# Second attention's queries and projection as plain fp32 matmuls

**Profiler page.** The page is one execution under the profiler, slowest core; times in us unless marked ns, Lnnn a source line. Parts: engine busy times, 40 slices in busy tenths (PEclk is TensorE's granted clock), DMA queues, the critical chain, the costliest instruction groups (busy, mean ns, idle before and its releaser), DMA issues.

```text
span 171.3 us, 2656 instructions; the slowest of 8 cores (165.8 to 171.3 us)
## 1 busy us (share of the span) xinstructions
PE 143.2 (84%) x924; PEld 119.7 (70%) x924; DVE 118.1 (69%) x235; ACT 99.2 (58%) x232; POOL 72.2 (42%) x104
## 2 busy tenths in 40 slices
PE   7699679698999989999908879669998999999522
PEld 7488457487998677788705478558887889998311
DVE  5428879976664617495399836797998977444992
ACT  3206989646784569980732725675939567424901
POOL 2389649987350540000550003096898275310000
PEclk9969999855557999999996999987999999999985
DMA  3889920000000499896000000000000000000001
GB/s 92 230 270 356 342 100 0 2 2 4 0 0 0 170 304 348 283 352 264 0 0 0 2 0 0 0 4 0 2 0 4 0 0 0 4 0 0 0 0 61
DMA packets 2576, 13.69 MB, mean 80 GB/s; under 512 B 635, under 2 KB 1412, under 8 KB 2052
## 3 DMA queue, kind: packets, MB, share of 16 engines
q1 hardware_dynamic: 2564, 13.53, 24.0%
HBM read 13.27 MB, written 0.26 MB: 79 GB/s over the span
## 4 chain that ended last, share of the span: by engine, by line
PE 32%; DVE 26%; DMA 19%; ACT 9%; POOL 7%; issue 5%; SPq 1%; DVEq 0%; ACTq 0%; POOLq 0%
DMA vis_qo<-in_vis 15%; DVE gated_raw L1447 6%; PE bank L1287 6%; PE bank L376 5%; DVE gated_weights L1453 4%; DMA front<-in_front 4%; POOL blocks L686 3%; PE bank L549 3%; PE bank L1273 3%; DVE w_room L1404 3%; ACT vision_probs L1323 2%; ACT blocks L665 2%; PE bank L1241 2%; PE bank L595 2%; PE bank L467 2%
## 5 line engine op out<-in xcount | busy, mean ns | idle before, releaser
L1175 POOL TENSOR_TENSOR wq_low<-vis_qo,wq_high 128x512 fp32r<-128x512 f32 x8 | 12.7, 1593 | 34.1 <-ACT wq_high L1169 34.1
L1323 ACT ACTIVATE vision_probs<-bank,vision_top 128x128 f32<-128x128 f32 x32 | 11.4, 381 | 9.8 <-DVE vision_top L1355 9.6
L376 PE MATMUL bank<-ones 128*128 128x128 f32 x100 | 14.9, 306 | 1.0 <-DVE ones L771 1.0
L549 PE MATMUL bank<-q_t,blocks 128*128 128x128 f32 x64 | 14.3, 362 | 1.3 <-ACT q_t L650 1.3
L376 PEld LDWEIGHTS bank<-ones 128*128 128x128 f32 x100 | 14.0, 220 | 1.8 <-DVE ones L771 1.0
L369 POOL TENSOR_TENSOR ln_rstd<-ln_var,minus_half 128x2 f32<-128x2 f32 x4 | 2.8, 706 | 25.7 <-DVE ln_var L359 25.7
L549 PEld LDWEIGHTS bank<-q_t,blocks 128*128 128x128 f32 x64 | 12.4, 269 | 1.6 <-ACT q_t L650 1.6
L846 DVE TENSOR_REDUCE top<-bank 128x4 f32<-128x512 f32 x16 | 10.6, 684 | 4.0 <-PE bank L527 4.0
L1345 POOL TENSOR_TENSOR vision_probs<-vision_probs,vision_den 128x512 f32<-128x512 f32 x8 | 9.4, 1170 | 7.7 <-DVE vision_den L1363 7.7
L765 POOL TENSOR_TENSOR probs_lo<-probs,probs_hi 128x512 f16<-128x512 f32 x8 | 9.8, 1233 | 6.4 <-ACT probs_hi L637 6.4
L636 ACT ACTIVATE probs<-bank 128x512 f32<-128x512 f32 x16 | 9.8, 612 | 3.8 <-PE bank L549 3.2
(11 more groups left out here) (221 smaller groups left out, 411.6 us busy)
## 6 DMA issues: line engine op xcount, KB each, us to landing
vis_qo<-in_vis SPq DMA_DIRECT2D x1, 4096.0 KB, 25.9
gated_raw<-in_gated SPq DMA_DIRECT2D x1, 3072.0 KB, 13.1
moe<-in_moe SPq DMA_DIRECT2D x1, 2816.0 KB, 17.7
vis<-in_vis SPq DMA_DIRECT2D x1, 1024.0 KB, 8.5
front<-in_front SPq DMA_DIRECT2D x3, 256.0 KB, 6.1
moe<-in_moe SPq DMA_DIRECT2D x1, 392.0 KB, 9.5
rows<-in_rows SPq DMA_DIRECT2D x1, 388.0 KB, 7.5
x<-in_x SPq DMA_DIRECT2D x1, 256.0 KB, 3.2
```

The lines of the kernel that those rows point to most:

```text
L376: last = pe.matmul(o[:, 0:P], t.ones[:], t.ones[:], start=True, stop=True)
L549: last = pe.matmul(o[:, r * P:(r + 1) * P], t.rope_blocks[g][:, gu, r, :], self.qt[b][:, u, :], start=True, stop=True)
L1175: pool.tensor_tensor(self.part(name, "low", g), self.whole(name, g), self.part(name, "high", g).bitcast(F32), ALU.subtract)\
L1323: last = act.activation(self.pr[g % self.NP][:, n, :], ps[("s1", g)][:, n * P:(n + 1) * P], ACT.Exp, scale=SCALE1, bias=self.top[:, g, n:n ...
```

**Timings so far.**

| what | value |
|---|---|
| time, median of 3 runs | 173.47 us (173.25 to 174.52) |
| profiled execution, its own time | 173.06 us |
| its span, slowest core (core 0) | 171.3 us (all cores 165.8 to 171.3) |
| busy: TensorE, VectorE, ScalarE, GpSimd | 143.2, 118.1, 99.2, 72.2 us |
| first matmul of the queries starts | 100.73 us |
| last matmul of the projection ends | 151.77 us |
| load of Wq and Wo (4,096 KB), issue to landing | 25.9 us |
| load of the gated weights (3,072 KB), issue to landing | 13.1 us |
| TensorE busy, 104 to 120 us and 130 to 152 us | 12.75 of 16.0, 21.75 of 22.0 us |

**Computes.**

```python
x = x + _L0_xattn_ref(_layernorm(x), ...)   # rotary attention, 32 heads
x = x + _L0_ffn_ref(_layernorm(x), ...)     # experts
# second attention: 16 heads of 128, 8 key/value heads
h = _layernorm(x)
q = (h @ Wq)                  # 256 -> 2048
k, v = ctx @ Wk, ctx @ Wv     # 128 -> 1024 each
attn = softmax(where(mask, q @ k.T / sqrt(128), -inf))
x = x + (attn @ v) @ Wo       # 2048 -> 256
x = x + gated(_layernorm(x))  # weights cast to e4m3
```

**Change tried.** The queries and the projection become plain fp32 matmuls on the loaded weights, on x and on the mixed values, without halves. The copies and subtractions that made the halves go, with their buffers. Wq and Wo are loaded by two transfers with a semaphore each. The chunks of the gated weights are ordered anew: three at the end of the experts instead of four, one ahead of the pipeline's first step, and four at steps 1, 3, 6 and 8 instead of 0, 2, 4 and 6.

```diff
@@ program, loads @@
-            load(t.vis_qo[:], a["vis"][:, wq_at:], "wq_wo_loaded")
+            for name in ("wq", "wo"):
+                at, n = VIS[name]
+                load(t.vis_qo[:, at - wq_at:at - wq_at + n], a["vis"][:, at:at + n], f"vision_{name}_loaded")
@@ Experts.activate @@
-        for i in range(chunks.EARLY):
-            if i < VIS_PARTS:
-                vis.high(act, "wq", i)
+        for i in range(chunks.N):
+            chunks.scale(act, i)
+        for i in range(chunks.N, chunks.EARLY):
             chunks.scale(act, i)
@@ VisionAttention @@
-        self.xt = {part: sb(f"xt2_{part}", [P, DK * T], F32R) for part in ("high", "low")}
+        self.xt = sb("xt2", [P, DK * T], F32)
...
-    def high(self, act, name, g):
...
-        act.activation(self.part(name, "high", g), self.whole(name, g), ACT.Copy).then_inc(sem(name + "_high"), 1)
-
-    def low(self, pool, name, g):
...
-        pool.tensor_tensor(self.part(name, "low", g), self.whole(name, g), self.part(name, "high", g).bitcast(F32), ALU.subtract)\
-            .then_inc(sem(name + "_low"), 1)
@@ multiply @@
-        pe.wait_ge(sem("xt2_high"), 1)
+        pe.wait_ge(sem("vision_wq_loaded"), 16)
+        ps.wait_emptied(pe, ("xt2",))
@@ queries @@
-            for w, x in PART_PAIRS:
...
-                for k in range(DK):
-                    last = pe.matmul(o[:, r * T:(r + 1) * T], self.part("wq", w, g)[:, k, r * P:(r + 1) * P], self.xt[x][:, k * T:(k + 1) * T],
-                                     start=(w, x) == PART_PAIRS[0] and k == 0, stop=(w, x) == PART_PAIRS[-1] and k == DK - 1)
+            for k in range(DK):
+                last = pe.matmul(o[:, r * T:(r + 1) * T], self.weight("wq", k * H1 + REP * g + r, P), self.xt[:, k * T:(k + 1) * T],
+                                 start=k == 0, stop=k == DK - 1)
@@ project @@
-        pe.wait_ge(self.t.sem("wo_low"), g + 1)
+        if g == 0:
+            pe.wait_ge(self.t.sem("vision_wo_loaded"), 16)
...
-                for w, z in PART_PAIRS:
-                    last = pe.matmul(o[:, 0:D], self.zt[z][g % self.NT][:, at:at + P], self.part("wo", w, g)[:, r, :],
...
+                last = pe.matmul(o[:, 0:D], self.zt[g % self.NT][:, at:at + P], self.weight("wo", g * REP + r, D),
+                                 start=g == 0 and r == 0, stop=g == KV1 - 1 and r == REP - 1, skip_group_check=True)
@@ activate @@
+        chunks.scale(act, chunks.EARLY)
         ps.wait_filled(act, ("xt2",))
-        act.activation(self.xt["high"][:], ps[("xt2",)][:], ACT.Copy).then_inc(sem("xt2_high"), 1)
+        ps.empty(act.activation(self.xt[:], ps[("xt2",)][:], ACT.Copy), ("xt2",))
         for s in range(KV1 + self.LAG):
-            if VIS_PARTS <= s + 2 < KV1:
-                self.high(act, "wq", s + 2)
-            if 0 <= s - self.TURN < KV1:
-                self.high(act, "wo", s - self.TURN)
...
-                act.activation(self.zt["high"][g % self.NT][:], ps[("z1", g)][:], ACT.Copy).then_inc(sem("z1_high"), 1)
+                ps.empty(act.activation(self.zt[g % self.NT][:], ps[("z1", g)][:], ACT.Copy), ("z1", g))
...
-            for i in chunks.at_step(s + 1) + (chunks.at_step(0) if s == 0 else []):
+            for i in chunks.at_step(s + 1):
                 chunks.scale(act, i)
@@ pool: prepare() goes; only the multiplication of the probabilities stays @@
-    def prepare(self, pool):
-
-        for g in range(VIS_PARTS):
-            self.low(pool, "wq", g)
...
@@ vector @@
-        dve.wait_ge(sem("xt2_high"), 1)
-        ps.empty(dve.tensor_tensor(self.xt["low"][:], ps[("xt2",)][:], self.xt["high"][:].bitcast(F32), ALU.subtract), ("xt2",))
+        chunks.sum(dve, chunks.EARLY)
+        chunks.round(dve, chunks.EARLY)
...
-            if 0 <= s - self.MIX < KV1:
-                g = s - self.MIX
-                dve.wait_ge(sem("z1_high"), g + 1)
-                ps.empty(dve.tensor_tensor(self.zt["low"][g % self.NT][:], ps[("z1", g)][:], self.zt["high"][g % self.NT][:].bitcast(F32),
-                                           ALU.subtract), ("z1", g))
@@ GatedWeights @@
-    STEPS = (0, 2, 4, 6)
-    EARLY = CHUNKS - len(STEPS)
+    STEPS = (1, 3, 6, 8)
+    EARLY = CHUNKS - 1 - len(STEPS)
...
-        return [self.EARLY + self.STEPS.index(s)] if s in self.STEPS else []
+        return [self.EARLY + 1 + self.STEPS.index(s)] if s in self.STEPS else []
```

More of the change, by code:

```diff
@@ L65 @@
 BIG = 1e30
-PART_PAIRS = (("high", "high"), ("low", "high"), ("high", "low"))
-VIS_PARTS = 3
 F = 1024
@@ L202, in program @@
     t.front = sb("front", [P, FRONT_COLS], F32)
-    with ExitStack() as stack:
-        t.vis_parts = {(name, part): [stack.enter_context(nc.sbuf_tensor(f"{name}_{part}{i}", [P, DK * REP * P], F32R)) for i in range(VIS_PARTS)]
-                       for name in ("wq", "wo") for part in ("high", "low")}
     t.moe = sb("moe", [P, MOE_COLS], F32)
@@ L298, in _ @@
             vis.keys_out(act)
-            moe.activate(act, chunks, vis)
+            moe.activate(act, chunks)
             vis.values_out(act)
@@ L309, in _ @@
             moe.pool(pool)
-            vis.prepare(pool)
             vis.pool(pool)
@@ L996, in spread_gates, with activate @@
                 ps.fill(last, ("wide", e // 2))
-    def activate(self, act, chunks, vis):
+    def activate(self, act, chunks):
         t, ps, sem = self.t, self.t.ps, self.t.sem
@@ L1141, in __init__ @@
         self.pt = [sb(f"attention_t{i}", [P, NB * REP * P], F32) for i in range(self.NT)]
-        self.zt = {part: [sb(f"vision_mixed_t_{part}{i}", [P, NB * REP * P], F32R) for i in range(self.NT)] for part in ("high", "low")}
+        self.zt = [sb(f"vision_mixed_t{i}", [P, NB * REP * P], F32) for i in range(self.NT)]
         self.top, self.den = sb("vision_top", [P, KV1, NB * REP], F32), sb("vision_den", [P, KV1, NB * REP], F32)
@@ L1148, in weight @@
         return self.t.vis[:, at:at + width] if at < first else self.t.vis_qo[:, at - first:at - first + width]
[L1150 to L1157, removed]
-    def high(self, act, name, g):
[L1161 to L1168, removed]
-        act.activation(self.part(name, "high", g), self.whole(name, g), ACT.Copy).then_inc(sem(name + "_high"), 1)
-    def low(self, pool, name, g):
-        sem = self.t.sem
-        pool.wait_ge(sem(name + "_high"), g + 1)
-        pool.tensor_tensor(self.part(name, "low", g), self.whole(name, g), self.part(name, "high", g).bitcast(F32), ALU.subtract)\
-            .then_inc(sem(name + "_low"), 1)
     def keys(self, pe):
@@ L1234, in queries @@
         o = ps.claim(pe, ("q1", g))
-        pe.wait_ge(t.sem("wq_low"), g + 1)
         for r in range(REP):
-            for w, x in PART_PAIRS:
-                if g == 0 and x == "low":
-                    ps.wait_emptied(pe, ("xt2",))
-                for k in range(DK):
-                    last = pe.matmul(o[:, r * T:(r + 1) * T], self.part("wq", w, g)[:, k, r * P:(r + 1) * P], self.xt[x][:, k * T:(k + 1) * T],
-                                     start=(w, x) == PART_PAIRS[0] and k == 0, stop=(w, x) == PART_PAIRS[-1] and k == DK - 1)
+            for k in range(DK):
+                last = pe.matmul(o[:, r * T:(r + 1) * T], self.weight("wq", k * H1 + REP * g + r, P), self.xt[:, k * T:(k + 1) * T],
+                                 start=k == 0, stop=k == DK - 1)
         ps.fill(last, ("q1", g))
@@ L1285, in project @@
                 at = (b * REP + r) * P
-                for w, z in PART_PAIRS:
-                    last = pe.matmul(o[:, 0:D], self.zt[z][g % self.NT][:, at:at + P], self.part("wo", w, g)[:, r, :],
-                                     start=g == 0 and r == 0 and (w, z) == PART_PAIRS[0],
-                                     stop=g == KV1 - 1 and r == REP - 1 and (w, z) == PART_PAIRS[-1], skip_group_check=True)
+                last = pe.matmul(o[:, 0:D], self.zt[g % self.NT][:, at:at + P], self.weight("wo", g * REP + r, D),
+                                 start=g == 0 and r == 0, stop=g == KV1 - 1 and r == REP - 1, skip_group_check=True)
             if g == KV1 - 1:
@@ L1337, in pool @@
         inverse_root(pool, self.t, 3)
[L1338 to L1348, removed]
+        for g in range(KV1):
+            pool.wait_ge(sem("den1_ready"), g + 1)
+            p = self.pr[g % self.NP]
+            pool.tensor_tensor(p[:], p[:], self.den[:, g, :].unsqueeze(2).to_broadcast([P, NB * REP, P]), ALU.mult)\
+                .then_inc(sem("attention_ready"), 1)
     def maxima(self, dve, g):
```

**Estimate beforehand.** The prediction took the kernel, where the change acts, as bound first by a wait and then by TensorE. From 173.5 us it took 6.2 for the earlier queries and 0.3 for the loop: 167.0 us, range 164.8 to 169.5.

**After the run.** Run time went down by 4.6%.

The kernel with the change takes 0.954 of the time before (95% interval 0.947 to 0.961): against 174.0 us, median of four runs, that is 166.0 us. The profile of the changed kernel is of its 180.9 us execution, so what follows is read from core 4, whose clock was not lowered (span 162.1 us, mean granted clock 0.912), and is set against core 4 before (span 171.1 us, 0.875), unless a row is named.

A forecast was written before the change was run, and what follows sets the result against it.

The forecast's parts named there:

- The wait for the weights: Ahead of the early chunks: VectorE's 4.56 us wait for ScalarE's first scaled chunk goes, so chunks start at 79.35 us.
- The early chunks: End of the experts: chunks cost about 2.5 us each without GpSimd; additions of x begin about 9 us earlier.
- What arrives of it: Between additions and queries: value matmuls, table load and scale intervene; queries start at about 94.5 instead of 100.7, gaining 6.2.
- The price of plain fp32: Queries and projection on TensorE: four fp32 matmuls take 1.73 us, 0.64 more per group, 5.1 in all.
- The loop: Second attention's loop: 51.0 us becomes about 49.4 of work and 1.3 of stalls, 50.7: even, or 0.3 less.
- The way to slower: Another wait keeps the queries' start, the loop keeps its stalls and pays 5.1: 178.6 us; slower by over 1% 0.03.

**Why the prediction was right.**

The forecast was 167.0 us, range 164.8 to 169.5; the kernel took 166.0. The main cause of the measured outcome is that the second attention's queries start earlier: counted from the same point in the experts, 25.15 us before on the core that set the time and 18.71 after, so 6.4 us (7.1 on core 4), with 1.6 us more from the attention's loop (50.75 and 49.15). They start earlier because VectorE no longer idles 4.56 us ahead of the early chunks of the gated weights, no longer shares that time with GpSimd's subtractions, and has one chunk less ahead of the additions of x.

- **The wait for the weights.** The forecast took ScalarE's wait for the load of Wq and Wo, which left VectorE idle for 4.56 us ahead of its chunks, as the first thing to go. It went. With the chunks scaled ahead of the high halves as the only edit to the kernel before, the time fell by 1.6%, 2.7 us; put back into the changed kernel, the wait costs 1.4%. It is a third of the gain.
- **The early chunks.** The forecast had 2.5 us for each chunk without GpSimd beside it, and additions about 9 us earlier. A chunk took 2.45 us, and the additions start 9.0 us earlier from the common start on the core that the forecast was read from (20.5 and 11.5 us). The parts add up: about 4.6 us for the wait, 2.4 for the first chunk, which took 4.83 us beside GpSimd, 2.45 for the chunk moved away, less 0.4 in which the additions now wait for TensorE. That GpSimd's subtractions slow the chunks is shown: three such subtractions, which feed nothing, put into the changed kernel with the old order of the chunks, brought the passes from 0.96 to 1.68 us, the additions 2.3 us later and the queries 2.9.
- **What arrives of it.** The forecast kept 6.2 of the 9 us, because value matmuls, a table load and a newly placed scale come between additions and queries. Measured are 6.4 of 9.0; the distance from additions to queries grew from 4.6 to 7.2 us. The last 1.15 us ahead of the queries TensorE stands, for ScalarE's copy of x behind the table load and the scale. So this step was right in mechanism and size.
- **The price of plain fp32.** The forecast read it from the mix, two fp32 products of 256 columns in 0.86, and put four at 1.73. Queries and projection cost 1.73 a group, to the digit. The Trainium skill, "FP8 and Floating Point Precision", section "TensorE Precision Notes", says that true fp32 goes through the array in 4 passes. The trace is in line with it: 0.43 us for 256 columns, 3.7 times the 1.42 / 12 = 0.118 of an fp32r product.
- **The loop.** The forecast had 49.4 us of work and 1.3 of stalls, 50.7 in all. The work came as forecast, TensorE was busy 49.56 us, but the stalls were 0.04 us. This is the term that was mis-sized: 0.3 us of gain forecast for the loop, 1.6 measured. It is why the time came out 1.0 under the forecast, and not the start of the queries, where 6.2 were forecast and 6.4 measured; that the sum began from 173.5 us, with 174.0 measured beside the changed kernel, hides 0.5 us of it. The forecast put all that the loop before spent beyond 44.3 us of products down to stalls behind VectorE and GpSimd. TensorE was idle for only 3.9 us of it (busy 47.22 of 51.10); in the other 2.9 us it was busy for longer than the forecast counted, in part at a lowered clock: 0.83 from 112 to 116 us and 0.75 from 116 to 120, right behind 4 us in which TensorE was busy for 1.85. The clock's share alone is not shown: the kernel before with the new order of the chunks had it at 1.00 throughout the loop, was still busy for 46.66 us and took 50.0, 0.8 less. In the changed loop it stayed at 1.00 too. What made TensorE wait stays open in part: all 16 of GpSimd's subtractions, put into a kernel with plain products, leave TensorE 0.3 us idle, but that kernel also has 5 us more of products to cover a wait.
- **What the forecast did not see.** It added the parts up as if each had its own price. They have not: the kernel before with the new order of the chunks and without the wait reached the same 0.954 with all its halves, and the changed kernel with the old order reached 0.950. With the wait gone, either part brings the additions to 13.5 or 14.1 us from the common start, and the layer norm brings the queries to 18.2 or 18.7. Both parts together bring the additions to 11.5 and the queries no further than 18.7, since there the value matmuls, the table load and the newly placed scale hold them. So the plain products are not faster on TensorE, and the reordering was not needed beside them.

The way to slower had another wait take over ahead of the queries and the loop keep its stalls. The first half came in small: TensorE's own work and ScalarE's copy took over, but kept only 2.6 of the 9.0 us. The second did not come.

**What to carry to other kernels.**

When an engine has work ahead of its critical task that waits for a late load, put that work behind the task before asking what the arithmetic costs: here one moved loop was worth 1.6%. More arithmetic on TensorE can be free where it takes work off three other engines in series with it: with the new order of the chunks in both, 0.64 us more of products for each group came with a loop 0.8 us shorter, as TensorE's idle time fell from 3.7 us to 0.04. And when a change has several parts, try each by itself: two of these gave 3.0% and 3.4% on top of the first, and no more together.

**What the runs showed of the hardware.**

- VectorE's passes with two inputs in SBUF took 1.92 us beside GpSimd's subtractions of two tensors and 1.68 beside those that read one tensor twice, 0.96 alone. A pass with a single input slowed as well, from 0.55 to 1.64 and 1.39 us.
- Where TensorE idles, the next products can run slower. In the kernel before with the scaled chunks ahead of the high halves, TensorE on core 0 was busy 1.38 of 4.0 us just before 92 us, and the granted clock then stood at 0.50 to 0.54 for the next 7 us; the twelve query products at the start of the loop took 2.57 us, and 1.75 in the kernel before, whose clock had sunk earlier (0.73 from 92 to 96 us) and was back at 1.00. In the loop of the changed kernel it stayed at 1.00.
- Cores differ by when a load lands: before the change the first copy of Wq started between 77.0 and 82.5 us on the eight cores, and spans ran from 165.8 to 171.3 us. Since the slowest core makes the time, a wait for a load costs its latest landing.
